# Key and value projections regrouped: three key units in one slot, value units in the slots between

**Trace summary.** The page is one execution under the profiler, slowest core; times in us unless marked ns, Lnnn a source line. Parts: engine busy times, 40 slices in busy tenths (PEclk is TensorE's granted clock), DMA queues, the critical chain, the costliest instruction groups (busy, mean ns, idle before and its releaser), DMA issues. The chain is left out here.

```text
span 943.9 us, 19297 instructions
## 1 busy us (share of the span) xinstructions
PE 808.3 (86%) x7771; PEld 677.9 (72%) x7771; DVE 568.9 (60%) x1090; ACT 554.7 (59%) x945; POOL 71.0 (8%) x84
## 2 busy tenths in 40 slices
PE   4954689998999999999999999999899989838855
PEld 3533478787878787878787878888787868627644
DVE  3695465655665666565756675666566556736736
ACT  2603156756676767676766676677767666623323
POOL 1021000000000000000000000000000000151633
PEclk8975799999999999999999999999999999967978
DMA  6009576775667575756676767676767664560331
GB/s 183 10 0 275 140 157 158 157 181 124 174 140 188 131 182 133 174 144 161 150 157 160 161 164 164 160 159 169 162 162 159 165 141 95 121 170 3 86 92 40
DMA packets 70280, 133.34 MB, mean 141 GB/s; under 512 B 24113, under 2 KB 53465, under 8 KB 70105
## 3 DMA queue, kind: packets, MB, share of 16 engines
q1 hardware_dynamic: 66016, 123.39, 54.9%
q0 software_dynamic: 2048, 7.34, 2.9%
q10 hardware_dynamic: 2128, 1.38, 0.5%
HBM read 52.59 MB, written 5.57 MB: 62 GB/s over the span
## 5 line engine op out<-in xcount | busy, mean ns | idle before, releaser
L1296 ACT ACTIVATE probsT<-ps_T 125x448 f32<-125x448 f32 x376 | 191.3, 544 | 170.7 <-PE ps_T L1168 157.1
L1398 DVE CUSTOM_DVE_ANT_0 scores<-ps_scores,mask_sb 112x1500 f32<-112x1500 f32 x128 | 219.7, 1716 | 72.9 <-PE ps_scores L1146 63.8
L1168 PE MATMUL ps_T<-ident,scores 112*128 112x112 f32 (+1 forms) x1536 | 194.7, 263 | 32.0 <-ACT probsT L1296 16.3
L1168 PEld LDWEIGHTS ps_T<-ident,scores 112*128 112x128 f32 (+1 forms) x1536 | 172.7, 146 | 59.3 <-ACT probsT L1296 24.9
L1284 ACT ACTIVATE scores<-scores,shift 112x1500 f32<-112x1500 f32 x128 | 197.3, 1542 | 2.8 <-issue 2.1
L1126 PE MATMUL ps_proj<-room,wkvT 128*128 128x500 f32 x576 | 160.3, 415 | 4.7 <-DVE room L1381 3.3
L1134 PE MATMUL ps_proj<-wkvT,room 128*125 128x256 f32 x1152 | 158.7, 287 | 5.2 <-DVE v_sb L1376 5.0
L1134 PEld LDWEIGHTS ps_proj<-wkvT,room 128*125 128x125 f32 x1152 | 145.4, 187 | 14.0 <-DVE v_sb L1376 5.2
L1385 DVE SCALAR_TENSOR_TENSOR room<-ps_proj,xbk,room 128x500 fp32r<-128x500 f32 x96 | 70.8, 738 | 108.8 <-ACT room L1279 108.6
L1126 PEld LDWEIGHTS ps_proj<-room,wkvT 128*128 128x128 f32 x576 | 105.6, 196 | 26.9 <-issue 5.1
L1146 PE MATMUL ps_scores<-k_stack,q_stack 96*112 96x500 f32 x384 | 117.9, 415 | 5.2 <-DVE shift L1398 5.1
(11 more groups left out here) (257 smaller groups left out, 579.2 us busy)
## 6 DMA issues: line engine op xcount, KB each, us to landing
k_stack<-room SPq DMA_DIRECT2D x384, 187.5 KB, 4.0
ctx_rows<-in_ctx SPq DMA_DIRECT2D x48, 500.0 KB
mask_sb<-in_mask_BxSxS_ff SPq DMA_DIRECT2D x32, 328.1 KB
q_stack<-q_hi SPq DMA_DIRECT2D x32, 112.0 KB, 5.5
q_hi<-k_stack SPq DMA_DIRECT2D x4, 448.0 KB, 3.8
q_lo<-k_stack SPq DMA_DIRECT2D x4, 448.0 KB, 4.0
q_stack<-q_lo SPq DMA_DIRECT2D x16, 112.0 KB, 5.5
x_sb<-in_x SPq DMA_DIRECT2D x1, 896.0 KB, 7.9
```

The source lines that it names most:

```text
L1168: last = nc.tensor.transpose(ps_T[0:wide, (TB * t + k) % 2, j * PN:(j + 1) * PN], scores[:, t % 2, key:key + wide], keep["ident"][0:PN, 0:PN])
L1296: nc.scalar.activation(probsT[:, t % 2, k * TC:(k + 1) * TC], ps_T[0:LT, (TB * t + k) % 2, 0:TC * PN].rearrange("p (j n) -> p j n", j=TC), ...
L1398: nc.vector.tensor_tensor_reduce(out=split(scores[:, t % 2], NC), in0=ps_scores[0:PN, :, 0:LC], in1=split(mask_sb[:, a], NC), scale=-1.0, ...
```

**Old kernel.**

- time, median of 3: 940.12 us (937.89 to 944.13)
- the profiled execution: 945.6 us, its span 943.9 us
- busy PE / DVE / ACT / POOL: 86% / 60% / 59% / 8% of the span
- TensorE clock, mean granted: 0.939
- L1398 DVE masked scores: x128, mean 1716 ns
- L1279 ACT high part of a K unit: x96, mean 674 ns
- L1385 DVE rest of a K unit: x96, mean 738 ns
- L1279's idle time before it: 62.5 us in all, of it 30.8 us released by the DMAs into `k_stack`
- L1168 matmuls' idle time before them: 32.0 us in all, of it 16.3 us released by ACT's L1296

**Computes.**

```python
q = _w8a8_linear(x, wq, bq).reshape(B, N, H, D).transpose(0, 2, 1, 3)
k = (cond @ wk.T + bk).reshape(B, L, H, D).transpose(0, 2, 1, 3)   # cond: 16 x 1500 x 256
v = (cond @ wv.T + bv).reshape(B, L, H, D).transpose(0, 2, 1, 3)
scores = jnp.einsum('bhnd,bhld->bhnl', q, k) * inv_sqrt_d + mask[:, None]
attn = jax.nn.softmax(scores, axis=-1)
o = jnp.einsum('bhnl,bhld->bhnd', attn, v)
```

**Modification.** The order of the K and V units in duos 1 to 3 is changed. Both lists hold the same units; the X units of duo 0 and the R unit at the end of slot 2 stay. Slot 0 of duo 2 and of duo 3 is now empty, and slot 2 of duo 1 and of duo 3 holds the three K units of a half. The first sequence is projected by another list (`FIRST`), and the last batch projects nothing; fifteen batches follow the list.

```diff
 UNITS = [
     ([("X", 0, 0), ("X", 0, 1)], [("X", 1, 0), ("X", 1, 1)], [("X", 2, 0), ("V", 0, 0), ("X", 2, 1)]),
-    ([("K", 0, 0)], [("K", 0, 1)], [("K", 0, 2), ("V", 1, 0)]),
-    ([("V", 2, 0)], [("V", 3, 0)], [("V", 4, 0)]),
-    ([("K", 1, 0)], [("K", 1, 1)], [("K", 1, 2), ("V", 5, 0)]),
+    ([("V", 1, 0)], [("V", 2, 0)], [("K", 0, 0), ("K", 0, 1), ("K", 0, 2)]),
+    ([], [("V", 3, 0)], [("V", 4, 0)]),
+    ([], [("V", 5, 0)], [("K", 1, 0), ("K", 1, 1), ("K", 1, 2)]),
 ]
```

**After the run.** Run time went up by 3.5%.

The changed kernel takes 975.09 us (median of 10 executions, 973.79 to 981.44) against 943.99 us for the kernel before (10 executions, 937.89 to 952.55). The ratio is 1.035, with a 95% interval of 1.0317 to 1.0384: slower by 3.5%, 31 us between the medians.

The account below looks back on a forecast made before the run. TensorE, busy nine tenths and more, was taken as the bound where the change acts. From 940 us, 43 us and 7 us lost and 15 us gained gave 975 us, shaded to 972 us, range 954 to 986 us.

Parts of the forecast that it names:

- The empty slots: Slot 0 of duos 2 and 3: one unit each moved to slot 2, 2 x 1.45 us in fifteen batches, 43 us lost.
- Three K units on two banks: Slot 2 with three K units in a row: hand-overs slightly exceed 1.45 us, 0.25 us on thirty slots, 7 us lost.
- The waits for the key stack's DMAs: K's first unit stands later, so ScalarE's DMA waits and TensorE's waits for its copies go: 15 us gained, bound 16.3 us.
- The sum: Whole kernel: 940 + 43 + 7 - 15 = 975 us, shaded to 972 us.
- The 3 us taken off: Whole kernel: 975 us shaded to 972 us, since other short waits may absorb some of the new idle.
- The other side: Slot 2 units fill TensorE idle, ScalarE's 30.8 us returns, empty slots lose 20 us: 928 us; faster by over 1%: 0.05.

Follow-up runs that it names:

- late keys: Against the kernel before: each half's first K unit moved to slot 1, the other two to slot 2, no slot empty; 925.27 us, ratio 0.9872.

**Why the prediction was right.**

A unit is a piece of TensorE's projection work for the next sequence (K for keys, V for values, X for transposes of the context rows) that stands in a slot of the main loop. The change is slower because it takes the unit out of slot 0 of two duos. That slot lies between the scores of two pairs, where TensorE waits in any case until VectorE has emptied the score banks (3.23 us from scores to scores with nothing in the slot, 3.29 us with a V unit of 1.67 us). The unit now stands behind the value products, where it costs its full pace, and the slot holds nothing but a wait: TensorE's idle time ahead of the scores went from 5.1 to 27.9 us. With two V units put back from slot 1 into slot 0, and all else of the change kept, the kernel took 943.85 us in place of 975.09. With VectorE's masking cut by 521 ns, and the slots left empty, it took 949.28 us.

Step by step:

- **The empty slots: forecast 43 us, 1.45 us each, as a unit was put at 1.5 us behind the value products and at 0.06 us in slot 0.** They cost 1.36 us each, in the trace of a kernel in which one slot was emptied and no DMA wait was in the way (a pair of batches took 91.86 us against 89.15): 1.42 us for the unit in its new place, less 0.06 us in slot 0. Thirty of them make an estimated 41 us.
- **Three K units on two banks: forecast 0.25 us each, 7 us.** The two stretches of a batch that hold three K units are longer in the changed kernel than with late keys and full slots, by 50.0 us over fifteen batches. Thirty moved units at 1.42 us are 42.5 us of it, and 7.5 us are left, 0.25 us each. This is a difference, not a measured wait; the wait that the trace shows there is 0.18 us. It isn't spread as forecast: the odd batches have 0.45 us each and the even ones next to nothing, as there a third unit behind two K units waited 0.18 us with late keys as well. About 1 us more is lost at the start of the next batch. And the size holds where slot 1 is full: behind an empty slot 1 the wait rose to 0.83 us.
- **The waits for the key stack's DMAs: forecast 15 us gained, with TensorE's 16.3 us of waits as a bound.** With the K units alone put later, and every slot full, the kernel took 925.27 us against 940.73 us in the same session; that is 15 us by the medians and 12 us by the ratio of 0.987 (7 to 17 us by its interval), and 14.7 us in the traces. The size held, the bound did not. The stretches with the wait alone became 18.8 us shorter, in part because after the two longest waits (3.62 and 2.44 us) TensorE's granted clock fell from 1.00 to 0.50, an estimated 1.4 us each time. On the other side 3.2 us were lost at the start of the next batch, where ScalarE comes late from the K units. The prediction had neither term; that what they leave is near 15 us is luck.
- **The sum.** It was 975 us, shaded to a forecast of 972 us, and 975.09 us was measured. By the three sizes the change costs 41 + 9 - 15 = 35 us, and up to the end of the fifteenth batch the profiled executions differ by 35.6 us. The 9 us (7.5 and about 1) are what was left of the difference when the other two had been taken off, so this sum is no check of them; the 41 and the 15 us were measured apart. Then comes a term that I hadn't: the last batch, whose units and code the change leaves alone, took 43.4 us in place of 49.7. So the close hit of the sum owes something to chance: its base was the 940 us of three executions, where ten gave 944, and the last batch gave 6 us back.
- **The 3 us taken off, since other short waits might absorb some of the new idle.** No wait that did so shows: TensorE's largest other wait, for the banks of the X units, is 21.2 us before and 21.3 us after. Where a longer wait was left it did absorb: with slot 0 of duo 2 emptied and the K units in their old places the kernel lost 12 us by the ratio and not 20, because ScalarE's DMA wait shrank from 23.2 to 7.1 us.
- **The other side, 928 us, in which slot 2 fills idle time that TensorE has today.** There was none to fill: a V unit added behind the value products cost 1.42 us. And of ScalarE's 30.8 us TensorE had felt 16.3 us as waits, and 14.7 us came back in all.

**What to carry to other kernels.**

Filler work is worth what the slot hides. Measure the interval between the two fixed operations with and without filler in it, from stretches of one trace: if they are equal, the filler is free there, and moving it elsewhere costs its full pace. A change that both removes a wait and empties such a slot should be taken apart: the late keys alone gave 15 us, and the empty slots that came with them took some 41. A change of order that brings long waits on TensorE, or takes them away, should also be looked at for the granted clock, as here a wait of 3.62 us cost about 1.4 us more than itself. And two idle times that fall in the same stretch don't add: the same empty slot cost nothing extra in the odd batches of the old order, which had a DMA wait behind it.

**What the runs showed of the hardware.**

TensorE's granted clock was 1.00 from batch 1 to batch 14 in six of the seven kernels. In the kernel before it fell to 0.50 twice there, each time after TensorE had stood still, for 3.62 and for 2.44 us; it did not fall after its five waits of 1.27 to 1.89 us. A K unit took 2.63 and 2.74 us at 0.50, and 1.60 us at 1.00. The executions of the kernel before differ, too: in one session they took 933.87 us at a mean granted clock of 0.949 and 946.26 us at 0.930. Whether it is these falls that come and go from one execution to the next isn't shown, as only one execution was profiled.

The last batch has stops of TensorE in the traces while GpSimd issues the indirect DMAs of the gathers. In the kernel before, one group of transposes began so:

```profile
847.53 1.03 PE L1168 MATMUL ps_T<-ident,scores 112*128 112x112 f32 x4 [13.59 <-issue]
```

TensorE, ScalarE and VectorE all stood still there for 13 us and more, and TensorE waited for nothing that the profile shows. In the changed kernel the stop is spread over single matmuls about 0.7 us apart at the same place in the batch:

```profile
874.53 0.26 PE L1182 MATMUL ps_out<-probsT,v_sb 125*32 125x112 f32 x1 [0.38 <-issue]
875.25 0.33 PE L1182 MATMUL ps_out<-probsT,v_sb 125*32 125x112 f32 x1 [0.47 <-issue]
875.98 0.34 PE L1182 MATMUL ps_out<-probsT,v_sb 125*32 125x112 f32 x1 [0.39 <-issue]
```

The last batch took 49.7 and 50.7 us in the two kernels that keep the K units in their old slots, and 43.4 to 43.8 us in the five with another order. The granted clock doesn't separate them: in the last batch it was 0.79 and 0.76 in the first two and 0.77 to 0.85 in the five, and the kernel with 0.77 among these (the one with the shorter masking) took 43.7 us. Each kernel has one profiled execution, and no run isolates the cause. It stays open, with a weight of 6 us.
